# A gated cross-attention and FFN kernel laid out anew: x loaded twice, weights transposed ahead, nine unrolled blocks

## The chip, the cores and the metric

The kernel runs on one core of one Trainium2 chip. The metric is the device time of one execution in microseconds; the figure given is the median of three runs. A core has five engines that work side by side: TensorE (PE in the profile, with PEld for its weight loads), VectorE (DVE), ScalarE (ACT), GpSimd (POOL) and SyncE (SP), which here only issues DMAs.

## The reference

`x` is (4, 1024, 256), the context (4, 64, 256), W (256, 256), the three FFN weights are int32 with a scale of 1/127, 768 hidden.

```python
x = x + tanh(g_xattn) * xattn(layernorm(x), ctx, W, b)
x = x + tanh(g_ffn)   * ffn(layernorm(x), w_gate, w_up, w_down)

def xattn(ix, iother, W, b):
    ex, eother = ix @ W.T + b, iother @ W.T + b
    return softmax(ex @ eother.T) @ iother        # per batch, 64 context rows
def ffn(x, wg, wu, wd):                           # weights / 127
    return (silu(x @ wg.T) * (x @ wu.T)) @ wd.T
```

The scores are computed as `xn @ key_T + b_dot`, with `key_T = W^T (W ctx^T + b)` and `b_dot = b . (W ctx^T + b)` made once at the start.

## The kernel before

4096 rows of x are cut into 32 tiles of 128 rows, and these into 8 blocks of 4 tiles. A block is one **step** `k` of a pipeline that is written out by hand on each engine, with semaphores between them. Step `k` does the FFN of block `k`, the attention of block `k+1` and the scores of block `k+2`; the first layer norm works on block `k+3`. On each engine the instructions of a step run in the order written. Steps 0 to 3 stand in a hardware loop, steps 4 to 7 are written out.

- **TensorE** (`step`, L797 on, calls in this order): `gate_up(k, 0)`, `gate_up(k, 1)`, `transpose_probs(k+1)`, `gate_up(k, 2)`, `attend(k+1)`, `gate_up` 3 and 4, `t1(k+2)` (8 transposes of the normalised x, L661), `gate_up(k, 5)`, `score(k+2)` (L668), `down(k, 0..2)` (L720), `t2(k+1)` (8 transposes of the second normalised x, L696), `down(k, 3..5)`. A `gate_up(k, c)` is 8 fp16 matmuls of 512 columns: the activations are split in a high and a low fp16 half (`xhi`, `xlo`), each against the gate and the up weights, two chunks of the 256 inputs. It may start when the SiLU (L284) and the product (L505) of chunk `c-2` are done, since there are two PSUM banks of each. A `down(k, c)` is 8 matmuls of 256 columns with the halves `hhi`, `hlo` of the hidden values.
- **ScalarE**: per chunk the SiLU (L284) and the cast to `hhi` (L290); the copy of the transposed probabilities (L275), the copies of `xn1_T` (L263), `xhi` (L280), and four exponentials (L269), which need another function table than the SiLU: an `ACT_TABLE_LOAD` before the exponentials and another before the next SiLU.
- **VectorE**: `split_probs` (L478 to L484), per chunk the product `h_of` (L505), `norm_stats` (four `bn_stats`, L422) for each of two layer norms, `add_attention` (L491), `norm_factors` (16 tiny dependent operations on 128x8, L431 to L455, with a Newton inverse square root, for both layer norms at once), `normalise` (L462, four operations for each of the two layer norms), `row_max` (L470, L473), `x_low` (L499), `add_ffn` (L518).
- **GpSimd**: `h_low`: the low half `hlo = h32 - hhi` of each chunk (L400), which `down` waits for.
- **SyncE** loads x, 512 KB a block, at most four blocks ahead, and stores the outputs.

Before step 0, W, the context and the three FFN weights are loaded in their natural layout with rows of 1 to 3 KB, cast to fp16 (two on ScalarE, one on GpSimd), transposed on TensorE (L758, L768) and copied back by ScalarE (L314). In this document G is the moment at which the first `gate_up` of a step starts, and T the moment at which `t2` of the block that follows starts on TensorE.

## Time and profile before

| | |
|---|---|
| time, median of 3 runs (range) | 214.03 us (212.76 to 214.04) |
| span of the profiled execution | 210.0 us |
| TensorE busy | 183.0 us, 87% |
| VectorE busy | 172.3 us, 82% |
| ScalarE busy | 113.0 us, 54% |
| GpSimd busy | 62.7 us, 30% |
| granted TensorE clock, mean | 0.983 |
| DMA | 12.01 MB, 57 GB/s over the span |

The profiled execution has a span, from its first to its last instruction, of 210.0 us; its own time is not given apart from the three run times, which lie 2.8 to 4.0 us above the span. Busy time of TensorE counts matmuls from start to modelled end, and these overlap, so starts of successive matmuls are what shows its pace. An instruction that is shown as long may have been held up by another engine while it ran.

### The profile page before, as it was taken

What the parts mean: (1) busy time and instruction counts of PE and PEld (TensorE: products, weight loads), DVE (VectorE), ACT (ScalarE), POOL (GpSimd) and SP (SyncE); (2) the same over time, 40 slices, a digit from 0 to 9 for tenths busy, and PEclk for the clock granted to TensorE, in tenths of its full rate; (3) what the DMA queues carried; (4) which work ended last, traced back from release to release, by engine and by line L of the source; (5) the groups of instructions that cost most, each with busy time, mean ns of one, the idle gap of its engine ahead of it and who ended that gap; (6) DMA issues with size and microseconds to landing.
All of it is one profiled execution on the core that took longest, in us unless ns stands there. A gap on an engine that the chain in (4) does not pass through costs nothing.

```text
span 210.0 us, 3747 instructions
## 1 busy us (share of the span) xinstructions
PE 183.0 (87%) x1230; PEld 129.0 (61%) x1230; DVE 172.3 (82%) x474; ACT 113.0 (54%) x235; POOL 62.7 (30%) x60
## 2 busy tenths in 40 slices
PE   7880999996999979996999699969999799959990
PEld 6670984565765765685557566657658645844470
DVE  2999698889889988898889898898899899976340
ACT  2372559571875367544856295728753675334620
POOL 1109000444025321542045304440253214422640
PEclk9997599999999999999999999999999999999999
DMA  6798300000050005000220002000200020002002
GB/s 217 233 276 325 103 0 0 5 0 0 2 203 0 0 0 192 8 0 0 100 100 0 0 8 95 2 0 3 100 2 3 0 100 0 3 0 101 0 3 105
DMA packets 6112, 12.01 MB, mean 57 GB/s; under 512 B 976, under 2 KB 3792, under 8 KB 6096
## 3 DMA queue, kind: packets, MB, share of 16 engines
q1 hardware_dynamic: 5120, 11.40, 15.5%
q10 hardware_dynamic: 976, 0.40, 0.7%
q8 instruction: 9, 0.15, 0.3%
q14 instruction: 7, 0.06, 0.1%
HBM read 7.60 MB, written 4.19 MB: 56 GB/s over the span
## 4 chain that ended last, share of the span: by engine, by line
issue 64%; POOL 24%; DMA 6%; POOLq 2%; SPq 1%; DVE 1%; PE 0%; DVEq 0%
POOL hlo L400 22%; DMA ctx_m<-in_ctx 6%; DVE y_sb L518 1%; POOL wu L410 1%; POOLq L42 1%; POOLq L399 1%; POOL ctx_hi L406 1%; SPq L200 0%; SPq L215 0%; POOLq L412 0%; PE out_ps L720 0%; SPq L213 0%; SPq L211 0%; POOL ctx_lo L408 0%; DVEq L517 0%
## 5 line engine op out<-in xcount | busy, mean ns | idle before, releaser
L400 POOL TENSOR_TENSOR hlo<-h,hhi 128x512 f16<-128x512 f32 x48 | 56.1, 1171 | 125.8 <-ACT hhi L290 125.8
L284 ACT ACTIVATE silu<-gate_ps 128x512 f32<-128x512 f32 x48 | 28.7, 597 | 34.5 <-PE up_ps L707 34.4
L505 DVE SCALAR_TENSOR_TENSOR h<-up_ps,silu 128x512 f32<-128x512 f32 x48 | 33.0, 688 | 13.7 <-ACT silu L284 13.5
L720 PE MATMUL out_ps<-wd_T,hhi 128*128 128x256 f16 x186 | 41.6, 273 | 0.1
L720 PE MATMUL out_ps<-wd_T,hlo 128*128 128x256 f16 x186 | 41.6, 272 | 0.0
L290 ACT CAST hhi<-h 128x512 f16<-128x512 f32 x48 | 29.3, 611 | 20.0 <-DVE h L505 20.0
L707 PE MATMUL gate_ps<-xhi,wg_T 128*128 128x512 f16 x96 | 28.8, 380 | 0.5 <-ACT xhi L280 0.3
L462 DVE TENSOR_SCALAR xn<-xs,mean,rsqrt 128x256 f32<-128x256 f32 (+1 forms) x64 | 28.6, 511 | 0.1
L707 PE MATMUL gate_ps<-xlo,wg_T 128*128 128x512 f16 x96 | 28.6, 379 | 0.0
L707 PE MATMUL up_ps<-xlo,wu_T 128*128 128x512 f16 x96 | 28.6, 379 | 0.0
L707 PE MATMUL up_ps<-xhi,wu_T 128*128 128x512 f16 x96 | 28.5, 379 | 0.0
L422 DVE BATCH_NORM_STATS2 stats<-xs 128x6 f32<-128x256 f32 (+1 forms) x64 | 22.3, 411 | 3.4 <-DMA xs<-in_x 3.4
L720 PEld LDWEIGHTS out_ps<-wd_T,hhi 128*128 128x128 f16 x186 | 18.5, 99 | 2.5 <-POOL hlo L400 0.3
L720 PEld LDWEIGHTS out_ps<-wd_T,hlo 128*128 128x128 f16 x186 | 18.2, 98 | 2.3
L696 PE MATMUL att_ps<-ident,xn 128*128 128x128 f32 x64 | 8.7, 280 | 12.4 <-DVE xn L462 12.3
L280 ACT ACTIVATE xhi<-att_ps 128x512 f16<-128x512 f32 x16 | 8.7, 595 | 15.7 <-PE att_ps L696 15.7
L707 PEld LDWEIGHTS gate_ps<-xlo,wg_T 128*128 128x128 f16 x96 | 9.4, 98 | 11.5 <-DVE xlo L499 0.3
L668 PEld LDWEIGHTS att_ps<-key_T,xn_T 128*128 128x128 f32 x128 | 15.4, 192 | 1.7 <-issue 0.7
L707 PEld LDWEIGHTS up_ps<-xlo,wu_T 128*128 128x128 f16 x96 | 9.4, 98 | 11.2
L707 PEld LDWEIGHTS up_ps<-xhi,wu_T 128*128 128x128 f16 x96 | 9.4, 98 | 11.2
L696 PEld LDWEIGHTS att_ps<-ident,xn 128*128 128x128 f32 x64 | 6.9, 141 | 14.5 <-DVE xn L462 14.5
L668 PE MATMUL att_ps<-key_T,xn_T 128*128 128x64 f32 (+1 forms) x128 | 15.3, 273 | 0.3 <-ACT xn_T L263 0.2
(101 smaller groups left out, 264.5 us busy)
## 6 DMA issues: line engine op xcount, KB each, us to landing
xs<-in_x SPq DMA_DIRECT2D x8, 512.0 KB, 3.7
out_y<-y_sb SPq DMA_DIRECT2D x7, 512.0 KB, 2.6
wg_int<-in_L_ffn_w_gate SPq DMA_DIRECT2D x1, 768.0 KB, 10.9
wu_int<-in_L_ffn_w_up SPq DMA_DIRECT2D x1, 768.0 KB, 13.0
wd_int<-in_L_ffn_w_down SPq DMA_DIRECT2D x1, 768.0 KB, 14.2
ctx_m<-in_ctx SPq DMA_DIRECT2D x2, 256.0 KB, 11.2
W_nat<-in_L_xattn_W ACTq DMA_DIRECT2D x1, 256.0 KB, 4.1
out_y<-y_sb SPq DMA_DIRECT2D x1, 256.0 KB, 3.2
```

The lines of the kernel that those rows point to most:

```text
L42: with ExitStack() as stack:
L280: nc.scalar.mul(xhi[:, c], att_ps[c][:], LN_SCALE).then_inc(xhi_ready, 1)
L284: nc.scalar.activation(silu[:, c % 2], gate_ps[c % 2][:], ACT.Silu, scale=1.0 / (LN_SCALE * QUANT)).then_inc(gate_free, 1)
L290: nc.scalar.copy(hhi[:, c], h32[:, c]).then_inc(hhi_ready, 1)
L400: nc.gpsimd.tensor_tensor(hlo[:, c], h32[:, c], hhi[:, c], ALU.subtract).then_inc(hlo_ready, 1)
L422: last = nc.vector.bn_stats(stats[:, w, j], x_tile(k, j))
L462: last = nc.vector.tensor_scalar(dst[:, j], x_tile(k, j), mean[:, w, j:j + 1], rsqrt[:, NEWTON, w, j:j + 1], ALU.subtract, ALU.mult)
L505: nc.vector.scalar_tensor_tensor(out=h32[:, c], in0=up_ps[c % 2][:], scalar=H_SCALE / (LN_SCALE * QUANT), in1=silu[:, c % 2], op0=ALU.mult ...
L668: last = mm(att_ps[0][:, j * M:(j + 1) * M], xn1_T[:, c, j * P:(j + 1) * P], key_T[:, c, bass.ds(batch * M, M)], start=(c == 0), stop=(c = ...
L696: last = nc.tensor.transpose(att_ps[c][:, j * P:(j + 1) * P], xn2[:, j, c * P:(c + 1) * P], ident[:])
L707: last = mm(bank[:], w_T[:, d, c * P:(c + 1) * P], half[:, d], start=(n == 0 and i == 0), stop=(n == 1 and i == DC - 1))
L720: last = mm(bank[:, (j % 2) * D:(j % 2 + 1) * D], half[:, c, j * P:(j + 1) * P], wd_T[:, c], start=(c == 0 and n == 0 and first), stop=(c ...
```

## The change

**Layouts.** The inputs come to the kernel laid out anew: x in the order of the tiles, x once more transposed (`x_T`), the context transposed, W both ways with b and the two gates appended, and the three FFN weights transposed; all as 128 contiguous rows. So the transposes of x, W, context and weights on TensorE and their copies on ScalarE go. GpSimd now casts all three weights to fp16 (two halves each). All loads are issued at the start, with no wait between them; x is loaded twice, 8.4 MB in all.

**First layer norm.** The scores are computed from raw `xT`. The mean is taken out by the keys: W is centred (`W_cen = 2 W - row sum of half means`, on GpSimd, with statistics by VectorE) and the keys are scaled by 0.5. The inverse deviation is applied to the scores in `row_max`, which now is one operation per tile (L418) where it was one per block.

**Second layer norm.** `normalise` moves from VectorE to ScalarE, as `Identity(scale * x + bias)` with scale `rsqrt` and bias `shift = -mean * rsqrt`, each a pointer to one value per partition. `norm_factors` gets a 17th operation for `shift`.

**Blocks.** Nine blocks of 2, 4, 4, 4, 4, 4, 4, 4, 2 tiles, all steps written out. The first layer norm's statistics are taken two blocks ahead. `down` chunks 0 to 3 stand ahead of `t2`, where it was 0 to 2.

```diff
+BLOCK_TILES = (2, 4, 4, 4, 4, 4, 4, 4, 2)
+MAX_TILES = 4
+BLOCK = MAX_TILES * P
...
+            def load_x(k):
+                lo, n = FIRST[k], BLOCK_TILES[k]
+                sp.dma_start(xs[:, lo * D:(lo + n) * D], x[bass.ds(lo * P * D, n * P * D)].rearrange("(p f) -> p f", p=P)).then_inc(x_in[k], 16)
+
+            def load_xT(k):
+                lo, n = FIRST[k], BLOCK_TILES[k]
+                sp.dma_start(xT[:, lo * D:(lo + n) * D], x_T[bass.ds(lo * P * D, n * P * D)].rearrange("(p f) -> p f", p=P)).then_inc(xT_in[k], 16)
+
+            sp.dma_start(ctx_T[:].rearrange("p c m -> p (c m)"), ctx_T_in).then_inc(ctxT_in, 16)
+            load_x(0)
+            load_xT(0)
+            sp.dma_start(wg_int[:], w_gate).then_inc(wg_in, 16)
+            sp.dma_start(wu_int[:], w_up).then_inc(wu_in, 16)
+            load_xT(1)
...
+            for k in range(NB):
+                next1, next2 = k + 1 < NB, k + 2 < NB
                 silu_gate(k, 0)
                 silu_gate(k, 1)
                 h_high(k, 0)
@@ -359,32 +306,24 @@
                 h_high(k, 2)
                 silu_gate(k, 4)
                 h_high(k, 3)
-                if next2:
-                    copy_t1(k + 2)
                 silu_gate(k, 5)
                 h_high(k, 4)
+                if next1:
+                    normalise(k + 1, k + 3)
                 h_high(k, 5)
                 if next1:
                     x_high(k + 1)
                 if next2:
                     exp_scores(k + 2)
 
...
+
+            def split_ctx(b):
+                cols = slice(b * D, (b + 1) * D)
+                nc.gpsimd.tensor_copy(ctx_hi[:, cols], ctx_m[:, cols]).then_inc(ctx_hi_done, 1)
+                pool.wait_ge(ctx_hi_done, b + 1)
+                nc.gpsimd.tensor_tensor(ctx_lo[:, cols], ctx_m[:, cols], ctx_hi[:, cols].bitcast(F32), ALU.subtract).then_inc(ctx_split, 1)
 
             def h_low(k, c):
+                n = BLOCK_TILES[k] * P
                 pool.wait_ge(hhi_ready, 6 * k + c + 1)
-                nc.gpsimd.tensor_tensor(hlo[:, c], h32[:, c], hhi[:, c], ALU.subtract).then_inc(hlo_ready, 1)
-
-            pool.wait_ge(b_in, 16)
+                nc.gpsimd.tensor_tensor(hlo[:, c, 0:n], h32[:, c, 0:n], hhi[:, c, 0:n], ALU.subtract).then_inc(hlo_ready, 1)
+
+            pool.wait_ge(WT_in, 16)
             for c in range(DC):
-                nc.gpsimd.tensor_copy(b_rep[:, c], b_col[:, c:c + 1].broadcast_to([P, P])).then_inc(b_rep_set, 1)
-            pool.wait_ge(ctxm_in, 32)
-            nc.gpsimd.tensor_copy(ctx_hi[:], ctx_m[:]).then_inc(ctx_split, 1)
-            pool.wait_ge(ctx_split, 1)
-            nc.gpsimd.tensor_tensor(ctx_lo[:], ctx_m[:], ctx_hi[:].bitcast(F32), ALU.subtract).then_inc(ctx_split, 1)
+                nc.gpsimd.tensor_copy(b_rep[:, c], W_T[:, B_COL + c:B_COL + c + 1].broadcast_to([P, P])).then_inc(b_rep_set, 1)
+            pool.wait_ge(w_mean, 1)
+            for c in range(DC):
+
+                nc.gpsimd.tensor_scalar(W_cen[:, c], W_nat[:, c], 2.0, w_sum[:, c:c + 1], ALU.mult, ALU.subtract).then_inc(W_centred, 1)
+            pool.wait_ge(ctxm_in[0], 16)
+            pool.wait_ge(ctxm_in[1], 16)
+            split_ctx(0)
+            pool.wait_ge(wg_in, 16)
+            for d in range(DC):
+                nc.gpsimd.tensor_copy(wg_T[:, d], wg_int[:, d * HID:(d + 1) * HID]).then_inc(wg16_ready, 1)
             pool.wait_ge(wu_in, 16)
...
-                v.tensor_scalar(mean[:, half], mean_sum[:, half], 0.5, None, ALU.mult).then_inc(ln_math, 1)
+                v.tensor_scalar(mean[:, half], mean_sum[:, half], -0.5, None, ALU.mult).then_inc(ln_math, 1)
...
-            def normalise(k, dst, m, w, ready):
-
-                dve.wait_ge(ln_math, LN_OPS * (m + 1))
-                for j in range(TILES):
-                    last = nc.vector.tensor_scalar(dst[:, j], x_tile(k, j), mean[:, w, j:j + 1],
-                                                   rsqrt[:, NEWTON, w, j:j + 1], ALU.subtract, ALU.mult)
-                last.then_inc(ready, 1)
+                dve.wait_ge(ln_math, n + 7 + 3 * NEWTON)
+                v.tensor_tensor(shift[:, half], mean[:, half], rsqrt[:, NEWTON, half], ALU.mult).then_inc(ln_math, 1)
 
             def row_max(a, batch):
-
+                n = BLOCK_TILES[a]
+                dve.wait_ge(ln_math, LN_OPS * (batch + 1))
                 dve.wait_ge(s_done, a + 1)
-                bd = b_dot[:, bass.ds(batch * M, M)].unsqueeze(1).broadcast_to([P, TILES, M])
-                nc.vector.tensor_tensor(scores[:], att_ps[0][:, 0:TILES * M].rearrange("p (j m) -> p j m", j=TILES),
-                                        bd, ALU.add).then_inc(s_added, 1)
+                for j in range(n):
+                    b = batch_of(a, j)
+                    last = v.scalar_tensor_tensor(out=scores[:, j], in0=att_ps[0][:, j * M:(j + 1) * M],
+                                                  scalar=rsqrt[:, NEWTON, 0, j:j + 1], in1=b_dot[:, b * M:(b + 1) * M],
+                                                  op0=ALU.mult, op1=ALU.add)
+                last.then_inc(s_added, 1)
                 dve.wait_ge(s_added, a + 1)
-                nc.vector.tensor_reduce(neg_max[:], scores[:], AX.X, ALU.max, negate=True).then_inc(max_ready, 1)
+                v.tensor_reduce(neg_max[:, 0:n], scores[:, 0:n], AX.X, ALU.max, negate=True).then_inc(max_ready, 1)
...
+                n = BLOCK_TILES[k] * P
+                dve.wait_ge(gate_free, 6 * k + c + 1)
+                v.scalar_tensor_tensor(out=h32[:, c, 0:n], in0=up_ps[c % 2][:, 0:n], scalar=H_SCALE / (LN_SCALE * QUANT),
+                                       in1=silu[:, c % 2, 0:n], op0=ALU.mult, op1=ALU.mult).then_inc(up_free, 1)
...
+            v.memset(ones_col[:], 1.0).then_inc(ones_set, 1)
+            v.memset(stats[:].rearrange("p a j s -> p (a j s)"), 1.0).then_inc(stats_set, 1)
+            dve.wait_ge(W_in, 16)
+            for c in range(DC):
+                v.bn_stats(w_stats[:, c], W_nat[:, c]).then_inc(w_bn, 1)
+            dve.wait_ge(w_bn, DC)
+            v.tensor_tensor(w_sum[:], w_stats[:, :, 1], w_stats[:, :, 4], ALU.add).then_inc(w_mean, 1)
+            dve.wait_ge(stats_set, 1)
             dve.wait_ge(x_in[0], 16)
             norm_stats(0, 0)
             norm_factors(0, slice(0, 1), 1)
-            normalise(0, xn1, 0, 0, xn1_ready)
+            dve.wait_ge(tanh_done, 1)
+            v.tensor_scalar(out_coef[:], g_tanh[:, 1:2], 1.0 / (H_SCALE * QUANT), None, ALU.mult).then_inc(coef_done, 1)
+            dve.wait_ge(bdot_copied, 1)
+            row_max(0, 0)
+            split_probs(0)
             dve.wait_ge(x_in[1], 16)
             norm_stats(1, 0)
             norm_factors(1, slice(0, 1), 2)
-            dve.wait_ge(bdot_copied, 1)
-            row_max(0, 0)
-
-            dve.wait_ge(t1_done, 2)
-            normalise(1, xn1, 1, 0, xn1_ready)
-            dve.wait_ge(tanh_done, 1)
-            nc.vector.tensor_scalar(out_coef[:], g_tanh[:, 1:2], 1.0 / (H_SCALE * QUANT), None, ALU.mult).then_inc(coef_done, 1)
-            split_probs(0)
-            dve.wait_ge(x_in[0], 32)
-            norm_stats(2, 0)
             add_attention(0)
             dve.wait_ge(x1_ready, 1)
             norm_stats(0, 1)
-            norm_factors(2, slice(0, 2), 4)
-            normalise(0, xn2, 2, 1, xn2_ready)
-            row_max(1, 0)
+            row_max(1, 1)
+            norm_factors(2, slice(1, 2), 3)
             x_low(0)
-            normalise(2, xn1, 2, 0, xn1_ready)
             dve.wait_ge(coef_done, 1)
             dve.wait_ge(bdot_copied, 2)
...
-            def step(k, i, par, batch2, next1, next2, next3, bn_count):
+            bn_count = 3
+            for k in range(NB):
+                next1, next2 = k + 1 < NB, k + 2 < NB
                 if next1:
                     split_probs(k + 1)
                 h_of(k, 0)
-                if next3:
-                    dve.wait_ge(x_in[1 - par], 16 * (i + par) + 32)
+                if next2:
+                    dve.wait_ge(x_in[k + 2], 16)
                 h_of(k, 1)
-                if next3:
-                    norm_stats(k + 3, 0)
+                if next2:
+                    norm_stats(k + 2, 0)
                 elif next1:
-                    largest_weight(0 if next2 else 2)
+                    largest_weight(2)
                 else:
                     find_wide_weights()
                 h_of(k, 2)
@@ -585,315 +531,219 @@
                     norm_stats(k + 1, 1)
                 h_of(k, 4)
                 if next1:
-                    norm_factors(k + 3, slice(0 if next3 else 1, 2), bn_count)
+                    bn_count += 2 if next2 else 1
+                    norm_factors(k + 3, slice(0 if next2 else 1, 2), bn_count)
                 h_of(k, 5)
-                if next1:
-                    normalise(k + 1, xn2, k + 3, 1, xn2_ready)
                 if next2:
-                    row_max(k + 2, batch2)
+                    row_max(k + 2, k + 3)
                 if next1:
                     x_low(k + 1)
                 else:
                     dve.wait_ge(wide_sum, 1)
-                    nc.vector.tensor_copy(wide_flag[:], att_ps[0][0:1, 0:1]).then_inc(flag_set, 1)
-                if next3:
-                    normalise(k + 3, xn1, k + 3, 0, xn1_ready)
-                elif next2:
-                    largest_weight(1)
-                add_ffn(k, i, par, Y_BANKS if next1 else LAST_Y_BANKS)
-
-            with dve.Fori(0, LOOPS) as i:
-                for par in range(2):
-                    step(2 * i + par, i, par, i + 1, True, True, True, 4 * i + 2 * par + 6)
-            for k in range(2 * LOOPS, BLOCKS):
-                bn_count = sum(a + 3 < BLOCKS for a in range(k + 1)) + sum(a + 1 < BLOCKS for a in range(k + 1)) + 4
-                step(k, k // 2, k % 2, k // 2 + 1, k + 1 < BLOCKS, k + 2 < BLOCKS, k + 3 < BLOCKS, bn_count)
+                    v.tensor_copy(wide_flag[:], att_ps[0][0:1, 0:1]).then_inc(flag_set, 1)
+                if k in (NB - 4, NB - 3):
+                    largest_weight(k - (NB - 4))
+                add_ffn(k)
...
-            def t1(a, after_attention=True):
-
-                if after_attention:
-                    pe.wait_ge(x1_ready, a)
-                pe.wait_ge(xn1_ready, a + 1)
-                for c in range(DC):
-                    for j in range(TILES):
-                        last = nc.tensor.transpose(att_ps[c][:, j * P:(j + 1) * P], xn1[:, j, c * P:(c + 1) * P], ident[:])
-                    last.then_inc(t1_done, 1)
-
-            def score(a, batch):
-                pe.wait_ge(t1_copied, 2 * a + 2)
-                for j in range(TILES):
+            def score(a):
+                pe.wait_ge(xT_in[a], 16)
+                for j in range(BLOCK_TILES[a]):
+                    b = batch_of(a, j)
                     for c in range(DC):
-                        last = mm(att_ps[0][:, j * M:(j + 1) * M], xn1_T[:, c, j * P:(j + 1) * P],
-                                  key_T[:, c, bass.ds(batch * M, M)], start=(c == 0), stop=(c == DC - 1))
+                        at = (FIRST[a] + j) * D + c * P
+                        last = mm(att_ps[0][:, j * M:(j + 1) * M], xT[:, at:at + P],
+                                  key_T[:, c, b * M:(b + 1) * M], start=(c == 0), stop=(c == DC - 1))
                 last.then_inc(s_done, 1)
...
             def gate_up(k, c):
-                pe.wait_ge(gate_free, 6 * k + c + 1)
-                pe.wait_ge(up_free, 6 * k + c + 1)
+                w = BLOCK_TILES[k] * P
+                if 6 * k + c >= 2:
+                    pe.wait_ge(gate_free, 6 * k + c - 1)
+                    pe.wait_ge(up_free, 6 * k + c - 1)
```

How TensorE's end of a step moves. Before (all steps but the last two), from the fifth `gate_up` on; `xn` is the normalised x, `key_T` the keys, `wd_T` the down weights:

```order
L707 MATMUL up_ps<-xlo,wu_T 128x512 x2
L658 REGISTER_ALU
L661 MATMUL att_ps<-ident,xn 128x128 x8
L700 REGISTER_ALU
L707 MATMUL gate_ps<-xhi,wg_T 128x512 x2
L707 MATMUL up_ps<-xhi,wu_T 128x512 x2
L707 MATMUL gate_ps<-xlo,wg_T 128x512 x2
L707 MATMUL up_ps<-xlo,wu_T 128x512 x2
L665 ISA
```

After the change, the same place of step 1:

```order
L622 MATMUL up_ps<-xlo,wu_T 128x512 x2
L622 MATMUL gate_ps<-xhi,wg_T 128x512 x2
L622 MATMUL up_ps<-xhi,wu_T 128x512 x2
L622 MATMUL gate_ps<-xlo,wg_T 128x512 x2
L622 MATMUL up_ps<-xlo,wu_T 128x512 x2
L580 MATMUL att_ps<-key_T,xT 128x64 x8
L635 MATMUL out_ps<-wd_T,hhi 128x256
```

The eight transposes of the first normalised x are gone, and the scores follow the sixth `gate_up` directly.

How ScalarE's end of a step moves. Before, from the fifth SiLU on:

```order
L284 ACTIVATE silu<-gate_ps 128x512
L289 REGISTER_ALU
L290 CAST hhi<-h 128x512
L262 ISA
L263 COPY xn_T<-att_ps 128x512
L262 REGISTER_ALU
L263 COPY xn_T<-att_ps 128x512
L284 ACTIVATE silu<-gate_ps 128x512
L289 REGISTER_ALU
L290 CAST hhi<-h 128x512
L289 REGISTER_ALU
L290 CAST hhi<-h 128x512
```

After, in step 1:

```order
L255 ACTIVATE silu<-gate_ps 128x512
L261 CAST hhi<-h 128x512
L255 ACTIVATE silu<-gate_ps 128x512
L261 CAST hhi<-h 128x512
L242 ACTIVATE xn<-xs,shift,rsqrt 128x256 x4
L261 CAST hhi<-h 128x512
L250 ACTIVATE xhi<-att_ps 128x512 x2
L230 ACT_TABLE_LOAD
L230 ACTIVATE probs,prob_sum<-scores,neg_max 128x64 x4
L255 ACT_TABLE_LOAD
```

The two copies of the transposed x are gone; the four operations of `normalise` stand between the fifth and the sixth cast. The table loads stand where they stood, two in each step.

## Rows read from the trace of the kernel before

**Rows 1.** Windows of two steps: engine busy us (instructions), clock, DMA share, GB/s.

```profile
78.00:100.35 22.35, 20.69 (x142) 14.42 (x140) 20.05 (x56) 13.28 (x28) 7.04 (x6) 1.00 0.13 47
...
145.05:167.40 22.35, 20.74 (x143) 14.48 (x141) 20.23 (x51) 13.33 (x28) 7.05 (x6) 1.00 0.06 25
```

**Rows 2.** Timeline of TensorE in one step: start, us, engine, line, operation, [idle <-releaser].

```profile
100.69 0.59 PE L707 MATMUL gate_ps<-xhi,wg_T 128*128 128x512 f16 x2
...
104.58 0.59 PE L707 MATMUL gate_ps<-xhi,wg_T 128*128 128x512 f16 x2
...
110.72 1.04 PE L661 MATMUL att_ps<-ident,xn 128*128 128x128 f32 x8
...
111.59 0.59 PE L707 MATMUL gate_ps<-xhi,wg_T 128*128 128x512 f16 x2
...
113.32 1.89 PE L668 MATMUL att_ps<-key_T,xn_T 128*128 x16
...
119.49 1.09 PE L696 MATMUL att_ps<-ident,xn 128*128 128x128 f32 x8 [1.65 <-DVE xn L462]
...
120.42 0.27 PE L720 MATMUL out_ps<-wd_T,hhi 128*128 128x256 f16 x1
```

**Rows 3.** Timeline of VectorE in the same step.

```profile
112.33 0.95 DVE L431 TENSOR_TENSOR mean_sum<-stats 128x8 f32<-128x8 f32 x1
...
114.81 1.07 DVE L452 SCALAR_TENSOR_TENSOR rsqrt_res<-rsqrt_sq,var_eps 128x8 f32<-128x8 f32 x1
...
116.52 0.17 DVE L455 SCALAR_TENSOR_TENSOR rsqrt<-rsqrt_res,rsqrt 128x8 f32<-128x8 f32 x1
...
117.22 2.21 DVE L462 TENSOR_SCALAR xn<-xs,mean,rsqrt 128x256 f32 x4
```

**Rows 4.** Timeline of GpSimd in the same step.

```profile
112.10 1.16 POOL L400 TENSOR_TENSOR hlo<-h,hhi 128x512 f16<-128x512 f32 x1 [0.57 <-ACT hhi L290]
114.70 1.16 POOL L400 TENSOR_TENSOR hlo<-h,hhi 128x512 f16<-128x512 f32 x1 [1.44 <-ACT hhi L290]
```

**Rows 5.** Timeline of ScalarE in the same step and into the next.

```profile
110.92 0.60 ACT L284 ACTIVATE silu<-gate_ps 128x512 f32<-128x512 f32 x1 [0.62 <-PE up_ps L707]
...
121.28 1.28 ACT L269 ACT_TABLE_LOAD   x1
...
125.33 0.60 ACT L284 ACTIVATE silu<-gate_ps 128x512 f32<-128x512 f32 x1
```

**Rows 6.** Groups by line and form, ScalarE: shapes, count, busy us, mean ns of one.

```profile
L296 ACT ACTIVATE eo_T<-gate_ps,b_col 128x64 f32<-128x64 f32 x2 | 0.5, 309 | 2.0 <-DMA b_col<-in_L_xattn_b 2.0
...
L318 ACT COPY ctx_T<-att_ps 128x256 f32<-128x256 f32 x1 | 0.4, 372 | 0.0
...
L308 ACT COPY b_dot<-up_ps 128x64 f32<-128x64 f32 x1 | 0.2, 232 | 0.0
```

**Rows 7.** Timeline of all engines before the first step.

```profile
4.32 1.41 DVE L422 BATCH_NORM_STATS2 stats<-xs 128x6 f32<-128x256 f32 x4 [3.38 <-DMA xs<-in_x]
...
19.05 1.53 POOL L410 CAST wu<-wu_int 128x1536 f16<-128x1536 int32 x1
...
19.29 1.57 DVE L480 TENSOR_TENSOR probs_hl<-probs,probs_hl 128x256 fp32r<-128x256 f32 x1
...
31.66 1.09 PE L696 MATMUL att_ps<-ident,xn 128*128 128x128 f32 x8
```

**Rows 8.** Windows in the first 25 us.

```profile
15.00:20.00 5.00, 0.18 (x2) 0.00 (x0) 4.96 (x7) 1.90 (x10) 4.44 (x3) 0.85 0.98 389
```

**Rows 9.** Windows around the fall of TensorE's clock.

```profile
19.00:25.00 6.00, 4.09 (x25) 4.03 (x26) 4.06 (x10) 2.72 (x4) 1.57 (x2) 0.50 0.42 147
```

**Rows 10.** Group by line, VectorE's product of SiLU and up: shapes, count, busy us, mean ns.

```profile
L505 DVE SCALAR_TENSOR_TENSOR h<-up_ps,silu 128x512 f32<-128x512 f32 x48 | 33.0, 688 | 13.7 <-ACT silu L284 13.5
```

**Rows 11.** Timeline of the last step: TensorE at its start, VectorE at its end.

```profile
188.31 0.59 PE L707 MATMUL gate_ps<-xhi,wg_T 128*128 128x512 f16 x2
...
204.56 0.48 DVE L518 SCALAR_TENSOR_TENSOR y_sb<-att_ps,out_coef,xs 128x256 f32<-128x256 f32 x1
```

663 lines of the change are left out of this document (287 added, 376 removed).

## The prediction, made before the changed kernel had run

> **What bounds the kernel now.** The windows by step come first: a step of four tiles takes 22.35 us, the same inside the hardware loop and where it is written out [rows 1]. So writing out the rest removes nothing from a step. TensorE is the engine to follow. Its timeline shows where the step goes, from G (first `gate_up`): 3.89 us for two `gate_up` and the transposed probabilities, 6.14 for `gate_up` 2 to 4 with `attend`, 0.87 for `t1`, 1.73 for the last `gate_up`, then 6.17 to T [rows 2]. Of these 6.17, three `down` chunks are 2.62 (three more fill the 2.62 from the end of `t2` to the next G, 0.87 each), the scores 1.7, and the rest, 1.8, is an idle stretch that ends with VectorE's `normalise`. So a step is 20.5 us of TensorE's work and 1.8 of waiting for one chain: SiLU 4, product 4, `norm_factors`, product 5, `normalise`.
>
> VectorE's rows show how long that chain is. The first operation of `norm_factors` takes 0.95 us and a later one 1.07, against 0.17 for its neighbour [rows 3]; GpSimd's `hlo` runs from 112.10 to 113.26 and from 114.70 to 115.86, and both slow operations end as it ends [rows 4]. A VectorE operation with both inputs in SBUF waits for GpSimd. The four `normalise` took 2.21 for the same reason.
>
> **A full step after the change.** Removed from TensorE: `t1`, 0.87. Its own work is then 22.35 - 1.82 - 0.87 = 19.66 us. Two chains now have to fit under that.
>
> *From T to `gate_up` 2.* ScalarE turns from `xhi` to the exponentials at T + 1.79, and the next SiLU starts 4.05 later, behind two table loads and four exponentials, at T + 5.84 [rows 2, 5]. SiLU 0.60 and the product 0.69 [rows 5, 10] bring `gate_up` 2 to T + 7.2 with handovers. Before, G was T + 3.55 and this was hidden: `gate_up` 2 was due at T + 7.44. Now only two `down` chunks stand behind `t2`, G is T + 2.67, and it is due at T + 6.56. A stall of 0.65 us appears where there was none.
>
> *From `gate_up` 2 to the next T.* `gate_up` 2 to 4 with `attend` 6.14, 0.20 to the start of SiLU 4 [rows 2, 5]: T + 13.55. From there `norm_factors` ended 5.77 later (116.69 - 110.92) [rows 3, 5]. It keeps both hold-ups: the cast and `hlo` of chunk 3 hang on SiLU 4, and the sixth `gate_up` comes 0.87 sooner, so `hlo` 4 does as well, still inside the 17 operations. The added `shift` is 0.2. Product 5 no longer lies between. End: T + 19.5. Then `normalise` on ScalarE, which is free there. No row shows a 128x256 operation with two pointers. A plain 128x256 copy takes 0.37; at 64 columns the form with one pointer takes 0.309 and the plain copy 0.232 [rows 6], so a pointer costs 0.08. Two make 0.53, and with 0.09 overlap (two of 0.60 started 0.50 apart) four take 1.9. Bounds: 1.2 with no cost for the pointers, 2.2 as long as VectorE's held-up group. I take 1.9, since the rows 6 show a cost for one. T' = T + 21.5. TensorE would be ready at T + 20.3 (7.2 + 6.14 + 1.73 + 1.73 + four chunks 3.5), so it stands idle 1.2. Check: 19.66 + 0.65 + 1.2 = 21.5. With the bounds: 20.8 to 21.9.
>
> The Trainium skill, page "ScalarE: Activation LUTs", section "What ACT_TABLE_LOAD costs", gives 186 ns + 0.833 ns per column, about 93 ns more for each pointer operand and the same overlap. By it four `normalise` are an estimated 2.06 us and the step 21.7, six steps 1 us more than in my sum. It speaks against the move to ScalarE as rows 6 do.
>
> So the step gains 0.85 us, not the 2.7 that a TensorE never kept waiting would gain: the wait at T shrinks from 1.8 to 1.2, and a new one of 0.65 appears at `gate_up` 2. VectorE, which loses both `normalise` groups of its 20.05 (2.21 and an estimated 1.4 for the one that is not held up) [rows 1, 3] and gains under 1 (a `row_max` operation per tile), is not the bound.
>
> **Before the first step.** T was 31.66 [rows 7]. Transposes and copies go, and loads come as long rows: the early 389 GB/s at full share came with rows of 3 to 4 KB [rows 8], so block 1's x (4.4 MB in) lands near 13 us. Loads are not what is waited for; VectorE's string is. From the first data near 5: statistics of W and `w_sum` 0.9, of block 0 0.7, factors 2.9 (17 by 0.17 and handovers), `row_max` 0.9, exponentials 0.7, `split_probs` 0.5, statistics of block 1 1.4 [rows 7], factors 2.9, attention added 0.8, statistics 0.7, scores of block 1 on TensorE 2.0 at full clock and 3.5 at half, `row_max` 1.35, factors 2.9, two `normalise` 1.0: 20.3 with the scores at 2.7. GpSimd meanwhile casts three weights where it cast one, 1.53 each, and such a cast held a VectorE operation for 1.57 that takes 0.42 free [rows 7]. W centring, one context split and the casts are 6.5 us of GpSimd, of which about half falls on VectorE's string: 3.4 (1.5 to 5.5). T of block 0 is 5.3 + 20.3 + 3.4 = 29.0 (27 to 31).
>
> **Step 0, two tiles of FFN but four tiles of everything else.** VectorE binds: its 20.05 of a step, less 3.6, less 3.3 (half of products, `x_low`, `add_ffn`), plus 0.6 is 13.8. Waits for `xhi`, for SiLU 0 behind the table load and, as TensorE's clock stood at 0.50, the lower of its two levels (1.2 GHz), from 19 to 25 us [rows 9], behind 5 us with 0.18 of work [rows 8], and a pause as long comes here, for `gate_up` 0 and 1 at half pace: 3.0. T of block 1 is 16.8 later, 45.8.
>
> **Six steps** of 21.5: 129.0. T of block 7 is 174.8.
>
> **Step 7** has two exponentials (0.7 less), half an `attend`, two `normalise` (1.0): T + 6.55, + 1.73 + 0.48 + 3.46 + 0.20, + 5.97, + 1.05 = 19.5. The chain, not TensorE's 16.8, sets it. Then `down` 5 waits for cast and `hlo` of chunk 5 behind `normalise` (0.60 + 1.16 [rows 4]): G is 2.7 later, 197.0.
>
> **Step 8**, two tiles: a `gate_up` is 0.87, but each waits for SiLU and product of the chunk two back (0.16 + 0.42 + 0.43 and handovers), pitch 1.0: 6.0. SiLU, product, cast, `hlo` 2.2, last `down` 1.0, last add 0.5. From there to the end of the span 5.0, as now (205.04 to 210.0 [rows 11]). 14.7; the whole last step was 21.7.
>
> **Sum:** 29.0 + 16.8 + 129.0 + 19.5 + 2.7 + 14.7 = 211.7 us of span, against 210.0. Against the median 214.03 the profiled span has 4.0 around it; kept, the time is **215.7 us**. The nine blocks cost more than they give: a short first block still needs a full round of the chain, and the pipeline has one round more.
>
> **Rivals.**
>
> *A: the chain fits, faster.* If `normalise` takes 1.2 and one of GpSimd's two hold-ups falls outside `norm_factors`, whose timing shifts by 0.87, the wait at T is gone: a step is 19.66 + 0.65 = 20.3, six are 7.2 less, step 7 loses 1.5, and the time is 207.0; with one of the two alone 211. For it: TensorE loses 0.87 of work for certain. Against: rows 3 and 4 show both hold-ups in every full step, and rows 6 the pointer's price. 0.25.
>
> *B: slower, through the start.* The point is whether GpSimd's casts and the half clock fall on the string before step 0 in full. All 6.5 us on VectorE give 3 more; scores, `t2` and the first four `gate_up` at half clock another 1.5; the time is 220. For it: one string with no cover, and 1.57 for 0.42 was seen. Against: GpSimd also waits for loads, which leaves gaps. 0.2.
>
> *C: the loads.* 12 MB asked for at once keep the queues full to 33 us and instruction fetches go the same way; a late landing of block 1's x at 20 us adds 3 to 4: 219. Rows 7 and 8 show no such wait at full share. 0.05.
>
> *The forecast* holds the remaining 0.5, with 213 to 218 from its bounds.
>
> **Numbers.** About 1% (2.1 us) is what a measurement can tell from no change: faster is under 211.9, slower over 216.2. Faster: A 0.22 and the lower edge of the forecast 0.04. Slower: B and C 0.25 and a third of the forecast's half, 0.14. The range 208 to 220 leaves out the stronger half of A and the end of B.
>
> **What would show it.** Pitch of steps 1 to 6 by windows: 21.5 (20.3 means A). Idle before `gate_up` 2 near 0.65, released by the SiLU; idle before `t2` near 1.2, released by ScalarE, no longer by VectorE. `normalise` 0.53 each. T of block 0 at 29, of block 1 at 46. TensorE's clock at its lower level before step 0. The forecast is wrong if the chain from SiLU 4 to T is not 7.9 us, or if step 7 takes TensorE's 16.8.

## The result: slower by 4%

The changed kernel takes 221.25 us (median of 4 runs, 220.94 to 222.23) against 213.69 us of the kernel before beside it (4 runs, 212.76 to 214.04): ratio 1.039, 95% interval 1.034 to 1.045. The forecast was 215.7 us with a range of 208 to 220, and it gave 0.39 to slower, 0.35 to the same and 0.26 to faster: wrong, the time is above the range. In some of its executions the kernel before takes longer at a lower granted clock (212.8 to 216.8 us at 0.927 to 0.974, against 209.6 to 212.5 us at 0.974 to 0.990); the ratios below leave most of these out, but the four beside the change all lie in the slower range, so its 1.039 may well be too small (e1_warm, 3 us faster by its median, has 1.041).

The windows from T to T, and the two last stretches, answer to [rows 1]. The columns are the window, its length, the busy time (instructions) of TensorE, its weight loads, VectorE, ScalarE and GpSimd, then the granted clock, DMA share and GB/s. Changed kernel:

```profile
33.23:50.82 17.59, 13.73 (x96) 11.09 (x96) 13.26 (x46) 8.64 (x20) 6.67 (x11) 0.84 0.02 7
50.82:72.54 21.72, 19.29 (x125) 12.52 (x125) 16.31 (x48) 14.07 (x30) 6.46 (x6) 1.00 0.04 13
...
159.40:181.40 22.00, 19.33 (x125) 12.41 (x125) 17.38 (x47) 14.29 (x30) 6.95 (x6) 1.00 0.06 25
181.40:202.33 20.93, 19.09 (x111) 11.79 (x111) 16.47 (x39) 12.47 (x24) 6.94 (x6) 0.92 0.06 25
202.33:218.80 16.47, 11.21 (x94) 8.55 (x94) 6.18 (x17) 5.28 (x15) 5.14 (x7) 0.93 0.14 50
```

A full step is 21.72 us instead of 22.35, so the steady state did get faster. The span, from the first to the last instruction of the profiled execution, is 8.8 us longer all the same (218.8 against 210.0). By marks: t2 of block 0 starts at 33.23 instead of 31.66 [rows 7], though it has two tiles in place of four; the eight steps up to t2 of the last block take 169.1 us where seven took 154.8 (31.66 to 186.50); and the end after it takes 16.5 where it took 23.5. That is +1.6, +14.3, -7.0. Up to the attention of block 0 on TensorE (`attend(0)`: 22.46 us, 23.06 before) the two kernels are level; what is lost before T of block 0 is lost behind it (10.77 us to T, 8.60 before).

The start, on TensorE (start, us, engine, line, operation, instructions, idle time before it and who ended that). In the order of the lines these are `keys(0)`, the scores of block 0, `context_out(1)`, `keys(1)`, the scores of block 1 and `t2(0)`:

```profile
9.26 1.97 PE L654 MATMUL gate_ps<-eo_T,W_cen 128*128 128x64 f32 x8 [3.48 <-POOL W_cen L352]
...
11.87 1.91 PE L580 MATMUL att_ps<-key_T,xT 128*128 128x64 f32 x8
13.58 2.87 PE L645 MATMUL out_ps<-ctx_T,W_T 128*128 128x192 f32 x8
17.27 2.93 PE L654 MATMUL out_ps<-eo_T,W_cen 128*128 128x192 f32 x8 [0.82 <-ACT eo_T L267]
...
24.49 3.02 PE L580 MATMUL att_ps<-key_T,xT 128*128 128x64 f32 x16 [1.32 <-DVE xs L441]
33.23 1.12 PE L607 MATMUL att_ps<-ident,xn 128*128 128x128 f32 x4 [5.72 <-ACT xn L242]
```

and the clock in the same stretch:

```profile
5.00:9.00 4.00, 0.78 (x7) 0.64 (x6) 2.93 (x15) 0.52 (x2) 2.17 (x3) 0.90 1.06 317
9.00:22.00 13.00, 11.83 (x42) 10.83 (x42) 5.98 (x29) 1.93 (x9) 6.01 (x9) 0.51 1.02 402
22.00:25.00 3.00, 1.22 (x9) 1.04 (x9) 2.69 (x13) 0.92 (x3) 0.00 (x0) 1.00 1.03 412
25.00:30.00 5.00, 2.51 (x14) 2.32 (x13) 2.12 (x13) 0.61 (x4) 0.00 (x0) 0.52 1.03 409
30.00:38.00 8.00, 4.52 (x20) 3.08 (x21) 3.93 (x18) 4.35 (x12) 0.00 (x0) 0.50 0.45 173
```

TensorE stood idle 3.48 us, waiting for the centred weight from GpSimd, and from then to 22 us it had the lower clock (1.2 GHz). `context_out(1)` takes 2.87 us where it took 1.52 in the kernel before, `keys(1)` 2.93 where it took 1.66. VectorE and ScalarE wait twice for it before the first probabilities are there:

```profile
13.93 0.48 DVE L418 SCALAR_TENSOR_TENSOR scores<-att_ps,rsqrt,b_dot 128x64 f32<-128x64 f32 x2 [3.35 <-PE att_ps L580]
...
16.49 0.73 ACT L267 ACTIVATE eo_T<-out_ps,W_T 128x192 f32<-128x192 f32 x2 [4.16 <-PE out_ps L645]
17.11 0.34 ACT L230 ACTIVATE probs<-scores,neg_max 128x64 f32<-128x64 f32 x1
```

The second wait is one of order. The row maxima were ready at 14.73 us, but on ScalarE the exponentials of block 0 (L230) stand behind the copy of `context_out(1)` (L267, `copy_eo(1)`); in the kernel before they stand ahead of it. Then VectorE (same columns):

```profile
17.91 0.42 DVE L428 CAST probs_hl<-probs 128x128 fp32r<-128x128 f32 x1 [3.18 <-ACT probs L230]
...
20.83 0.17 DVE L385 TENSOR_TENSOR mean_sum<-stats 128x4 f32<-128x4 f32 x1
...
23.56 0.88 DVE L441 SCALAR_TENSOR_TENSOR xs<-att_ps,attn_coef,xs 128x256 f32<-128x256 f32 x2
24.47 0.75 DVE L378 BATCH_NORM_STATS2 stats<-xs 128x6 f32<-128x256 f32 x2
28.04 0.86 DVE L418 SCALAR_TENSOR_TENSOR scores<-att_ps,rsqrt,b_dot 128x64 f32<-128x64 f32 x4 [2.81 <-PE att_ps L580]
...
29.27 0.15 DVE L385 TENSOR_TENSOR mean_sum<-stats 128x4 f32<-128x4 f32 x1
...
31.89 0.16 DVE L410 TENSOR_TENSOR shift<-mean,rsqrt 128x4 f32<-128x4 f32 x1
```

A whole string of norm factors for block 1 (20.83 to 23.6) stands between block 0's attention and its addition to x, and block 1's scores stand ahead of the factors that block 0's `t2` needs. In the kernel before, the string for block 1 ran at 11.2 to 13.8 us, one further string served block 2's first norm and block 0's second, and `row_max(1)` came behind it.

### The profile page after: what moved, and what is told of

It reads as the page before. It is cut to its first block, busy times and chain, and to the rows that moved or that the text cites. A ratio compares the mean times of both kernels' runs of the same rounds, so it can differ in the third digit from the quotient of the medians.

```text
span 218.8 us, 3331 instructions
## 1 busy us (share of the span) xinstructions
PE 182.4 (83%) x1161; PEld 128.1 (59%) x1161; DVE 153.6 (70%) x476; ACT 119.4 (55%) x257; POOL 69.3 (32%) x78
## 4 chain that ended last, share of the span: by engine, by line
DVE 35%; PE 30%; ACT 24%; issue 3%; DMA 2%; POOL 2%; POOLq 0%; ACTq 0%; DVEq 0%
PE gate_ps L622 9%; PE up_ps L622 8%; ACT xn L242 8%; DVE h L456 6%; DVE stats L378 5%; DVE rsqrt_sq L402 5%; ACT silu L255 4%; ACT probs L230 4%; ACT xhi L250 3%; ACT L255 3%; ACT L230 3%; PE att_ps L596 3%; DVE mean_sum L385 3%; PE att_ps L607 3%; DVE rsqrt_res L404 3%
## 5 line engine op out<-in xcount | busy, mean ns | idle before, releaser
L344 POOL TENSOR_TENSOR hlo<-h,hhi 128x512 f16<-128x512 f32 (+1 forms) x54 | 56.8, 1053 | 133.9 <-ACT hhi L261 133.8
L255 ACT ACTIVATE silu<-gate_ps 128x512 f32<-128x512 f32 (+1 forms) x54 | 29.1, 550 | 36.4 <-PE up_ps L622 36.4
L456 DVE SCALAR_TENSOR_TENSOR h<-up_ps,silu 128x512 f32<-128x512 f32 (+1 forms) x54 | 33.3, 626 | 19.3 <-ACT silu L255 19.3
L622 PE MATMUL gate_ps<-xhi,wg_T 128*128 128x512 f16 (+1 forms) x108 | 30.1, 360 | 4.7 <-DVE h L456 4.4
L261 ACT CAST hhi<-h 128x512 f16<-128x512 f32 (+1 forms) x54 | 30.4, 563 | 2.1 <-DVE h L456 2.1
L622 PE MATMUL up_ps<-xlo,wu_T 128*128 128x512 f16 (+1 forms) x108 | 30.1, 361 | 0.0
L622 PE MATMUL gate_ps<-xlo,wg_T 128*128 128x512 f16 (+1 forms) x108 | 30.1, 361 | 0.0
L622 PE MATMUL up_ps<-xhi,wu_T 128*128 128x512 f16 (+1 forms) x108 | 30.0, 360 | 0.0
L378 DVE BATCH_NORM_STATS2 stats<-xs 128x6 f32<-128x256 f32 x64 | 22.5, 411 | 0.0
L635 PEld LDWEIGHTS out_ps<-wd_T,hhi 128*128 128x128 f16 x192 | 19.5, 102 | 4.0 <-POOL hlo L344 1.3
L580 PEld LDWEIGHTS att_ps<-key_T,xT 128*128 128x128 f32 x128 | 17.3, 211 | 2.4 <-DVE xs L441 1.5
```

The lines of the kernel that those rows point to most:

```text
L255: nc.scalar.activation(silu[:, c % 2, 0:n], gate_ps[c % 2][:, 0:n], ACT.Silu, scale=1.0 / (LN_SCALE * QUANT)).then_inc(gate_free, 1)
L261: nc.scalar.copy(hhi[:, c, 0:n], h32[:, c, 0:n]).then_inc(hhi_ready, 1)
L344: nc.gpsimd.tensor_tensor(hlo[:, c, 0:n], h32[:, c, 0:n], hhi[:, c, 0:n], ALU.subtract).then_inc(hlo_ready, 1)
L378: last = v.bn_stats(stats[:, w, j], x_tile(FIRST[k] + j))
L456: v.scalar_tensor_tensor(out=h32[:, c, 0:n], in0=up_ps[c % 2][:, 0:n], scalar=H_SCALE / (LN_SCALE * QUANT), in1=silu[:, c % 2, 0:n], op0=A ...
L580: last = mm(att_ps[0][:, j * M:(j + 1) * M], xT[:, at:at + P], key_T[:, c, b * M:(b + 1) * M], start=(c == 0), stop=(c == DC - 1))
```

## The experiments

Each time stands beside a median of the kernel before taken with it. These medians moved from 210.99 to 213.69 us, so medians of two kernels from different rows of that column may differ by 1% for no reason of their own; the ratio with its interval says how sure a difference from the kernel before is. Differences under 1% are read from marks in the traces: T0 is the start of `t2` of block 0, T1 that of the next block, the pitch that of a full step.

| kernel | time (before, beside it) | ratio, 95% | T0 | T1 | pitch |
|---|---|---|---|---|---|
| the change | 221.25 (213.69) | 1.034 to 1.045 | 33.23 | 50.82 | 21.72 |
| e1_warm | 218.22 (213.06) | 1.030 to 1.053 | 32.06 | 47.73 | 21.71 |
| e2_order | 220.37 (213.06) | 1.036 to 1.068 | 30.81 | 48.82 | 21.72 |
| e3_eight | 217.75 (213.06) | 1.021 to 1.049 | 38.27 | 61.19 | 21.71 |
| e4_one_table, one run | 219.5 (213.06) | - | 33.25 | 51.39 | 20.98 |
| e5_joint | 217.32 (211.94) | 1.018 to 1.030 | 31.96 | 48.70 | 21.72 |
| e6_split_norm | 216.7 (211.94) | 1.017 to 1.026 | 33.34 | 49.83 | 21.26 |
| e7_w_first | 219.07 (211.94) | 1.029 to 1.038 | 31.22 | 48.16 | 21.72 |
| e8_all | 208.31 (211.94) | 0.979 to 0.994 | 25.52 | 41.50 | 21.26 |
| e9_act_order | 206.85 (210.99) | 0.968 to 0.986 | 23.81 | 41.00 | 21.25 |
| e10_eight_all | 204.58 (210.99) | 0.957 to 0.973 | 28.24 | 51.70 | 21.25 |
| e11_before_cold | 214.25 (210.99) | 1.008 to 1.016 | 32.59 | 53.37 | 22.35 |
| e12_norm_vector | 229.05 (210.99) | 1.081 to 1.092 | 32.72 | 49.87 | 22.6 to 23.6 |
| e13_order_only | 216.06 (211.93) | 1.016 to 1.035 | 27.18 | 45.83 | 21.72 |
| e14_clock_only | 215.34 (211.93) | 1.013 to 1.027 | 29.60 | 46.57 | 21.72 |
| e15_no_warm | 205.32 (211.93) | 0.964 to 0.977 | 28.46 | 53.00 | 21.26 |

### Four first edits

**e1_warm**

```diff
             context_out(0)
+            keep_warm(15)
             pe.wait_ge(W_centred, DC)
...
             score(1)
+            keep_warm(24)
             t2(0)
```

> The changed kernel with 15 transposes of the identity between the first context_out and keys, and 24 between score(1) and t2(0), where TensorE stands idle 3.5 and 5.7 us. Theory 1 (the late start is TensorE at half clock: granted 0.5 from 9 to 22 us and 26 to 38 us): keys, b_dot, score, context_out and keys of the rest take half as long, T of block 0 comes 3 to 5 us earlier (from 33.2 to 28 to 30), gate_up 0 and 1 run at full clock, the time is 4 to 6 us lower, 215.5 to 217.5 us. Rival (VectorE's string sets the start, the clock is a by-stander): T of block 0 within 1 us of 33.2, time 220 to 221.5.

T0 fell by 1.2 us and T1 by 3.1, the profiled span by 2.6 and the median by 3.0: between the two theories. TensorE's scores of block 0 came at 10.61 instead of 11.87, but it stood idle 4.72 us behind VectorE's string before the scores of block 1, and the clock fell there. The warm-up helped and did not reach the length of the stretch it would have had to cover.

**e2_order**

```diff
-            row_max(1, 1)
             norm_factors(2, slice(1, 2), 3)
+            row_max(1, 1)
```

> The changed kernel with norm_factors(2) ahead of row_max(1, 1), so that VectorE computes the factors while it now waits 2.8 us for the scores of block 1. If the start is one string of waits: T of block 0 is 2.5 to 2.8 us earlier (30.6) and the time 2 to 3 us lower, 218.5 to 219.3. Rival (the exponentials of block 1, which then come 2.7 us earlier or not, or the loads set the start): T of block 0 moves by under 1 us, time above 220.

T0 fell by 2.4 us, just under the expected range, and T1 by 2.0. Only about half of it is the order; the rest is the clock, which rose sooner in this execution, so that `score(1)` started at 23.27 and not at 24.49. The medians differ by 0.9 us and were not taken side by side, so the time confirms nothing by itself.

**e3_eight**

```diff
-BLOCK_TILES = (2, 4, 4, 4, 4, 4, 4, 4, 2)
+BLOCK_TILES = (4,) * 8
```

> The changed kernel with eight blocks of four tiles in place of nine of 2, 4 x7, 2 (the last block's outputs in banks as the kernel before had them). Theory (the ninth round of the pipeline is what the partition costs, since each round is bound by its chain of waits and not by its tiles): T of block 0 0.5 to 2 us later, seven pitches of 21.7 from T of block 0 to T of block 7, no tenth stage: the span is 33.2 + 1.5 + 7 x 21.7 + 23.5 = 210, time 212.5 to 213.5, 8 us less. Rival (the short blocks pay for themselves through an earlier start and a shorter end, about 7 us together): time within 2 us of 221.2.

A miss in size: 3.5 us by the medians and 2.0 by the profiled spans, not 8. T0 is 5.0 us later with the two tiles more, and the step saved gives 7 back. Beside the kernel before this is the fair comparison, block for block: T0 at 38.27 against 31.66, T1 at 61.19 against 52.44. Of the 8.8 us that the start and the first step lose, six faster steps return 3.2, and the end takes another 1.3.

**e4_one_table** (Exp in place of SiLU, so SiLU is left out and no table is loaded inside a step)

```diff
-                                     ACT.Silu, scale=1.0 / (LN_SCALE * QUANT)
+                                     ACT.Exp, scale=1.0 / (16 * LN_SCALE * QUANT)
```

> The changed kernel with the exponential in place of SiLU in the FFN, so the FFN's activation is left out and replaced by another; no function table is loaded inside a step. Theory (two chains in series, T to gate_up 2 and gate_up 2 to the next T): the wait ahead of gate_up 2 (0.57 us) goes, the one ahead of t2 (1.15) stays, pitch 21.7 falls to 21.1. Rival (the table loads are on the whole chain): pitch falls by 2.6 until TensorE's own 19.7 binds. Rival 2 (the loads are covered): pitch stays 21.7.

Pitch 20.98, by one profiled run: the 0.57 us of waiting before `gate_up` 2 is gone and the 1.14 before `t2` stays. So, as far as one execution shows, the two stalls are separate; the first belongs to the table loads, the second to the chain through the norm.

### The start and the chain, one edit each

**e5_joint**

```diff
-            norm_factors(1, slice(0, 1), 2)
             add_attention(0)
...
-            row_max(1, 1)
-            norm_factors(2, slice(1, 2), 3)
+            norm_factors(1, slice(0, 2), 3)
+            row_max(1, 1)
```

> The change with the norm factors of block 1's first norm and block 0's second norm worked out in one string of 17 instructions, behind add_attention(0) and ahead of row_max(1), as the kernel before has them; nothing else differs. Theory 'order on VectorE': block 0's second norm waits behind a string of its own for block 1 (20.8 to 23.6 us in the changed kernel) and behind block 1's scores (2.81 us of waiting for TensorE, then 1.3 us of work); one string saves both, 5 to 6 us of the 33.2 us at which the transposes of t2(0) start, so t2(0) at 27.5 to 28.5 us and a time of 214.5 to 216.5 us. Theory 'clock alone': TensorE's half clock sets the start, and t2(0) comes less than 1.5 us earlier (time 219.5 to 221.5).

T0 31.96, only 1.3 us earlier: by that mark this was the result of the theory "clock alone" (the time, 217.32, lies between the ranges of both). It was not that theory's evidence, though. TensorE still waited 4.74 us for ScalarE's `xn`, and on ScalarE `exp_scores(1)` stands ahead of `normalise(0)`; since `row_max(1)` now comes behind the factors, `normalise(0)` had to wait for block 1's exponentials. The edit took one queue out and put another in its place; e13 below takes both.

**e6_split_norm**

```diff
-                for j in range(BLOCK_TILES[a]):              # normalise, ScalarE
+                for j in range(BLOCK_TILES[a] // 2):
...
+                if next1:
+                    normalise(k + 1, k + 3)                  # the other half, VectorE
                 h_of(k, 5)
```

> The change with half of the tiles of normalise(k) on VectorE (0.35 to 0.4 us each there) and half on ScalarE (two take 1.09 us), side by side. Theory 'chain': a steady step is set by h_of(3), norm factors, normalise, t2, so the idle time before t2 of 1.14 us falls to about 0.1 to 0.3 us and the pitch from 21.72 to 20.7 to 20.9 us; time 213 to 215 us. Rival 'ScalarE or VectorE take it back': the two tiles on VectorE hold up h_of(5), so that the next step's gate_up waits longer (0.6 to 1.2 us more) and the pitch stays within 0.3 us of 21.72; time 219.5 to 221.5.

The pitch fell to 21.26, half of what was expected, and the time, 216.7, lies between the two ranges. TensorE in a step of it:

```profile
92.09 0.65 PE L617 MATMUL att_ps<-ident,xn 128*128 128x128 f32 x4 [0.16 <-ACT xn L242]
93.10 0.66 PE L617 MATMUL att_ps<-ident,xn 128*128 128x128 f32 x4 [0.36 <-DVE scores L425]
...
113.35 0.66 PE L617 MATMUL att_ps<-ident,xn 128*128 128x128 f32 x4 [0.16 <-ACT xn L242]
```

The wait of 1.14 us became 0.16, and behind it a new one appeared: the second half of `t2` overwrites the bank of the scores, which `row_max` now reads later, since two tiles and `h_of(5)` stand ahead of it.

**e7_w_first**

```diff
+                v.tensor_scalar(W_cen[:, c], W_nat[:, c], 2.0, w_sum[:, c:c + 1], ...)   # VectorE
-                nc.gpsimd.tensor_scalar(W_cen[:, c], ...)
...
             context_out(0)
+            context_out(1)
             pe.wait_ge(W_centred, DC)
...
             copy_eo(0)                                       # ScalarE
+            copy_eo(1)
...
-            copy_eo(1)
             exp_scores(0)
```

> The change with the centred weight W_cen computed on VectorE right after its row sums (about 0.35 us each where GpSimd took 1.1 us each) and with context_out(1) on TensorE ahead of keys(0), where TensorE was idle for 3.5 us. Theory 'clock': no idle stretch is left in front of keys(0), TensorE stays at full clock to the scores of block 0, which come at 10 to 10.5 us (13.9 in the changed kernel), and t2(0) starts 1 to 2.5 us earlier; time 217.5 to 220. Theory 'order on VectorE': scores of block 0 come as early, but the strings of VectorE behind them take the gain, t2(0) less than 1 us earlier.

The edit changes ScalarE's order too: the exponentials of block 0 no longer stand behind `copy_eo(1)`, as they did in the changed kernel from 14.73 to 17.11 us, and come at 13.34. T0 31.22, 2.0 us earlier. There is no idle stretch ahead of `keys(0)` any more and the clock is 1.00 to 15 us. Then TensorE waits 4.75 us for VectorE and the rest of the start is at 0.50 again.

**e8_all** joins e5, e6 and e7 and adds `keep_warm(6)` ahead of the transposes of probs and `keep_warm(10)` ahead of `t2(0)`.

> All three edits together (one string of norm factors, normalise split over two engines, W_cen on VectorE with context_out(1) early) and 6 + 10 transposes of the identity on TensorE where it would be idle before the transposes of probs and of t2(0). If the start and the chain are what the changed kernel lost, t2(0) starts at 24 to 26 us, the pitch is 20.7 to 20.9 us, and the time is 203.5 to 208 us, under both kernels. If something else bounds (loads: x of block 2 lands late; or TensorE at half clock again), the time is 210 us or more.

208.31 us, below the kernel before, T0 at 25.52. The three single edits had given 1.3, 0 and 2.0 us at T0; together, with 16 transposes added, they give 7.7. Each alone ran into a queue that another removes; the transposes are hardly part of it (e15 below). It ended 0.3 us above its range because the pitch is 21.26.

### Undoing parts

**e9_act_order** is e8 with

```diff
-            exp_scores(1)
             normalise(0, 1)
+            exp_scores(1)
```

> The kernel with all three edits and 16 transposes of the identity (208.31 us), with ScalarE's tiles of normalise(0) ahead of exp_scores(1). Theory 'order on ScalarE': there t2(0) waited 1.87 us for ScalarE, which stood in exp_scores(1) behind block 1's scores, while VectorE's own tile was done at 22.2 us; so t2(0) comes 1.5 to 2.5 us earlier, at 23 to 24 us, and the time is 206 to 207.3 us. Rival: exp_scores(1) is then late for split_probs(1), which stands ahead of h_of(0) on VectorE, and step 0 takes the gain back (under 0.5 us of gain in the time).

T0 fell by 1.7 us, T1 by 0.5: by the marks, the rival. The profiled spans are 206.0 and 206.1. The four times are 205.3, 205.5, 208.2 and 208.2 us and the trace is of one of the longer ones, so the time does not decide. The first `gate_up` found `xhi` late by 0.97 us, because the exponentials now stood between `t2` and `x_high(0)`. And T0 was held by what had been added to help:

```profile
21.68 2.34 PE L674 MATMUL att_ps<-ident 128*128 128x128 f32 x10
22.22 0.60 ACT L242 ACTIVATE xn<-xs,shift,rsqrt 128x256 f32<-128x256 f32 x1 [7.06 <-DVE shift L406]
...
23.81 1.06 PE L615 MATMUL att_ps<-ident,xn 128*128 128x128 f32 x4
```

`xn` was there at 22.82 us, but the ten transposes of the identity, at the lower clock (0.50 from 22 to 26 us), stood ahead of `t2(0)` until 23.8: 1.0 us.

**e10_eight_all** is e9 with eight blocks.

> The same with eight blocks of four tiles instead of nine (2, 4 x 7, 2). Theory 'a block has a fixed price': the first two tiles more before t2(0) cost 3 to 4 us there now, and the step saved gives back what eight blocks gave in the changed kernel (3.5 us net of 5 us at the start); time 1 to 4 us below the kernel with nine blocks, 202.5 to 206. Rival 'the short first block pays': with the start no longer held up by VectorE's order and TensorE's clock, nine blocks hide the start better, and eight are equal or up to 2 us slower.

204.58 us, ratio 0.965. Two tiles more before `t2(0)` cost 4.4 us (28.24 against 23.81), and the span is 3.1 us shorter. Its clock stays at its upper level for most of the start, and the step is as in e6. The granted clock in 40 slices of the span, in tenths of full speed, with that of the changed kernel below it in a block of its own:

```profile
PEclk9969985999999999999999999999999999999999
```

```profile
PEclk9755855999999999999999999999999996999997
```

**e11_before_cold**

```diff
-            keep_warm(5)
             pe.wait_ge(W_T_copied, 1)
             pe.wait_ge(ctx_T_copied, 1)
             context_out(0)
-            keep_warm(4)
```

> The kernel before without its 5 and 4 transposes of the identity around context_out(0) (the first 15 stay), which the change has left out too. Theory 'clock': TensorE gets half clock from about 8 us as in the changed kernel, and what leads to the scores of block 0 (keys, t1, b_dots, score at 11.85 us) takes 2 to 3 us more, of which VectorE's and GpSimd's waits behind it (probs split at 16.8 us, TensorE idle for 5.7 us before the transposes of probs) take 1 us or so; the time is 0.5 to 2 us above the kernel before. Rival 'hidden': GpSimd's casts hold VectorE's split of probs to 20.9 us whatever TensorE does, so the time is within 0.5 us of the kernel before.

T0 0.9 us later than in the kernel before, and every later T as well; ratio 1.012. The granted clock from 8 to 16 us was 0.79 where it was 1.00. The profiled span grew by 2.3 us, of which 1.4 lie behind the last `t2`, where the clock was lower (0.63 over the first 4.6 us). So nine small transposes that compute nothing were worth about 1 us at the start. The change dropped them.

**e12_norm_vector** moves `normalise` back to VectorE, behind `h_of(5)`.

```diff
                 h_of(k, 5)
+                if next1:
+                    normalise(k + 1, k + 3)      # all tiles, VectorE
```

> The change with normalise(k) moved back to VectorE, all four tiles, behind h_of(5) as the kernel before has it. Theory 'same chain': h_of(5) (0.6 us) and four tiles at 0.35 us end 2.0 us after shift, where ScalarE's four tiles end 2.1 us after it, so the idle time before t2 stays at 1.0 to 1.2 us and the pitch at 21.6 to 21.8 us; at the start one tile pair takes 0.7 us where ScalarE took 1.1 and waited for exp_scores(1), 1 to 1.5 us earlier; time 219.5 to 221. Rival 'VectorE is short': row_max, x_low and add_ffn come 1.4 us later, a wait before gate_up or the next probs grows, and the pitch goes to 22.2 us or more; time 223 to 226.

229.05 us: much worse than both theories. VectorE and GpSimd in one step of it, then the windows of three steps:

```profile
94.30 2.21 DVE L405 TENSOR_SCALAR xn<-xs,rsqrt,shift 128x256 f32<-128x256 f32 x4
...
116.32 0.68 DVE L453 SCALAR_TENSOR_TENSOR h<-up_ps,silu 128x512 f32<-128x512 f32 x1
116.92 2.21 DVE L405 TENSOR_SCALAR xn<-xs,rsqrt,shift 128x256 f32<-128x256 f32 x4
```

```profile
95.11 1.25 POOL L334 TENSOR_TENSOR hlo<-h,hhi 128x512 f16<-128x512 f32 x1 [3.17 <-ACT hhi L254]
...
117.73 1.24 POOL L334 TENSOR_TENSOR hlo<-h,hhi 128x512 f16<-128x512 f32 x1 [3.17 <-ACT hhi L254]
```

```profile
72.96:96.56 23.60, 21.72 (x132) 14.16 (x133) 19.48 (x55) 12.42 (x25) 7.04 (x6) 0.93 0.06 23
96.56:119.18 22.62, 20.22 (x132) 13.41 (x132) 19.43 (x55) 12.47 (x25) 7.02 (x6) 1.00 0.06 24
...
141.80:165.40 23.60, 21.73 (x132) 14.40 (x132) 19.40 (x55) 12.41 (x25) 7.04 (x6) 0.93 0.06 24
```

On VectorE the four tiles took 2.21 us and not 1.4, as before the change [rows 3], since GpSimd's `hlo` of the last chunk runs in the middle of them; the wait before `t2` is then 1.76 us (+0.6), and `t2` itself takes 0.3 us longer, since its second half waits for `row_max`. That accounts for 22.62. In four of the six steps TensorE's clock fell (mean 0.93), in the first after a wait of 3.20 us and in three after 1.76, which adds up to 1.0 us a step. So the move of `normalise` to ScalarE was the part of the change that paid: 0.9 us a step by the pitch and up to 1.0 more where the clock falls, 6.8 us of span in all. Without it the step would be longer than before the change (22.62 against 22.35), though `t1` is gone.

### Clock or order

**e13_order_only** is e5 with ScalarE's `normalise(0)` ahead of `exp_scores(1)`.

> The changed kernel with only the order of the vector and scalar work at the start changed: one string of norm factors behind add_attention(0) and ahead of row_max(1), and normalise(0) ahead of exp_scores(1) on ScalarE. TensorE's order, its warm-up and W_cen stay as the change has them. Theory 'order': the transposes t2(0) wait for xs + 0.75 + 3.2 + 1.1 us; with probs(0) as late as in the changed kernel (17.1 us) t2(0) comes at 29 to 30 us (33.2 there), time 217 to 218.5. Theory 'clock': below 1.5 us of gain at t2(0).

**e14_clock_only** is e7 with `keep_warm(36)` ahead of `score(1)` and `keep_warm(24)` ahead of `t2(0)`.

> The changed kernel with TensorE kept busy and nothing reordered on the chain of VectorE: W_cen on VectorE, context_out(1) ahead of keys(0), 36 transposes of the identity ahead of score(1) and 24 ahead of t2(0). Theory 'clock': the scores of block 1 (3.7 us at the lower level) and the first gate_ups (0.42 us per pair) run at the upper level; t2(0) at 28.5 to 30 us and step 0 takes 1.5 us less; time 214.5 to 216.5. Theory 'order': t2(0) stays at 30.5 or later since three strings of norm factors still stand behind one another, and only step 0 is shorter; time 217 to 219.

TensorE in the changed kernel, above, waited 5.72 us for `xn`; in e13 and in e14:

```profile
27.18 1.12 PE L606 MATMUL att_ps<-ident,xn 128*128 128x128 f32 x4 [1.57 <-ACT xn L242]
```

```profile
22.29 2.00 PE L579 MATMUL att_ps<-key_T,xT 128*128 128x64 f32 x16 [0.44 <-DVE xs L437]
...
29.60 0.71 PE L606 MATMUL att_ps<-ident,xn 128*128 128x128 f32 x4 [2.68 <-ACT xn L242]
```

e13 gained 6.0 us at T0 and 5.0 at T1, more than expected. Part of it is again the clock, which was back by 16 us there:

```profile
16.00:18.00 2.00, 1.18 (x7) 0.88 (x7) 0.00 (x1) 1.39 (x6) 0.17 (x1) 0.99 0.99 402
```

So `attend(0)` started at 20.62 and not at 22.46, which is 1.8 us. The other 4.2 lie behind `attend(0)` and are the order's. The 1.8 could only be kept because the order was mended: in e12, whose start has the order of the change, the clock was back as soon (0.88 from 16 to 18 us) and `attend(0)` came at 19.70, and T0 was 0.5 us earlier, for VectorE's string still ended at 22.74.

e14 is worth 3.6 and 4.3, but it is not the clock alone, as its name says: with e7 it has `W_cen` early and `exp_scores(0)` ahead of the wait for `context_out(1)`. Of the 3.6, 2.2 are there when `score(1)` starts (22.29 for 24.49), from these and the clock together, not taken apart. The other 1.4 lie between the start of `score(1)` and `row_max(1)`, where TensorE took 2.00 us for 3.02: that part is the clock's. Where only transposes were added (e1) T0 moved by 1.2.

With order, clock and `W_cen` together (e9) it is 9.4 and 9.8. Whether that is more than the single gains added up is not shown: e9 also has one of its two tiles of `normalise(0)` on VectorE (0.60 us in place of 1.09) and lost 1.0 us to its own transposes. Of the two theories neither had it alone.

**e15_no_warm** is e10 without its 16 transposes of the identity.

> The kernel with eight blocks and all edits (204.58 us) without its 6 + 10 transposes of the identity. Theory 'order is enough': with no string of VectorE in the way the idle stretches are short, and the time stays within 0.7 us of it. Theory 'clock': TensorE's clock falls again before the scores of block 1, score(1) and the first step's gate_ups take 1.5 to 3 us more, time 206 to 207.5.

T0 0.2 us later, T1 1.3, span 204.3 against 203.0; the ratios (0.970 and 0.965) can't tell them apart. The median, 0.7 us above that of e10, is between the two theories: with the order mended, transposes that compute nothing are worth about 1 us at most.

## Why the prediction was wrong

The span came out at 218.8 where the sum said 211.7. Term by term:

- **"Before the first step", 29.0, measured 33.23 (+4.2): the step that failed.** The sum let VectorE's string run on with TensorE and ScalarE hidden behind it, but for `scores` of block 1 at 2.7 us. Two waits in that string had no term, 5.7 us in all: 3.35 us for the scores of block 0, and 2.4 us (14.73 to 17.11) for `exp_scores(0)`, which the change had put behind `copy_eo(1)` on ScalarE. Behind them stand two things that were in the diff: the wait of `keys(0)` for `W_cen`, which moved behind statistics on VectorE and 2.28 us of GpSimd (I had counted it as GpSimd's load only), and the nine `keep_warm` transposes that were dropped. Together they left TensorE idle for 3.48 us and at its lower clock until 22 us. With TensorE kept busy, `W_cen` early and `exp_scores(0)` ahead, T0 is 29.60 (e14): in total the rest of the sum was nearly right, in part because errors cancel. The other part, 3.4 us for GpSimd holding up VectorE, was sized too high for the changed kernel: there one operation of `split_probs` took 0.80 us where its neighbour took 0.42, and hardly another was held, because late scores had moved VectorE's work behind the casts of the gate and up weights. At full speed (e14) the two took 0.79 and 0.80, a small one 0.60, and the string of block 1's factors 3.9 instead of 2.8: about 2 us. The order of the strings behind `attend(0)`, worth 4.2 us (e13), was in the sum as the change has it, and is no part of the error.
- **Step 0, 16.8, measured 17.59 (+0.8).** The half clock was forecast here, in this step, and was there (0.50 from 30 to 38 us).
- **Six steps of 21.5, measured 21.72 each but the last, 22.00 (+1.6).** The chain from SiLU 4 to T took 8.08 us (107.90 to 115.98) where 7.9 were forecast, and the stalls stood where they were forecast, TensorE in a step:

```profile
94.25 1.09 PE L607 MATMUL att_ps<-ident,xn 128*128 128x128 f32 x8 [1.14 <-ACT xn L242]
...
101.55 0.59 PE L622 MATMUL gate_ps<-xhi,wg_T 128*128 128x512 f16 x2 [0.57 <-DVE h L456]
...
115.98 1.09 PE L607 MATMUL att_ps<-ident,xn 128*128 128x128 f32 x8 [1.15 <-ACT xn L242]
```

  0.57 for 0.65 and 1.15 for 1.2. Both hold-ups of VectorE by GpSimd stayed, also as forecast (0.87 and 1.01 us, answering to [rows 3, 4]):

```profile
109.39 0.87 DVE L385 TENSOR_TENSOR mean_sum<-stats 128x8 f32<-128x8 f32 x1
...
110.99 1.01 DVE L402 TENSOR_TENSOR rsqrt_sq<-rsqrt 128x8 f32<-128x8 f32 x1
```

```profile
109.08 1.16 POOL L344 TENSOR_TENSOR hlo<-h,hhi 128x512 f16<-128x512 f32 x1 [0.56 <-ACT hhi L261]
110.82 1.16 POOL L344 TENSOR_TENSOR hlo<-h,hhi 128x512 f16<-128x512 f32 x1 [0.58 <-ACT hhi L261]
```

  The size of one term was off: `normalise` took 589 ns a tile and 2.07 us for four, not 0.53 and 1.9. [Rows 6] have only small shapes with pointers, and a difference of 0.08 us was read off between kinds that also differ otherwise.

```profile
L242 ACT ACTIVATE xn<-xs,shift,rsqrt 128x256 f32<-128x256 f32 x32 | 16.7, 589 | 26.7 <-DVE shift L410 26.7
```

  By the price in the Trainium skill, "ScalarE: Activation LUTs", section "What ACT_TABLE_LOAD costs", the estimate in the prediction was 2.06 and a step of 21.7. The trace agrees with both, and of the two values weighed there it was the better.
- **Step 7, 19.5, measured 20.93 (+1.4).** After 2.03 us of waiting for `xn`, TensorE's clock fell (0.62 from 181.4 to 185.0 us, 0.92 over the step); where the clock stayed up there (e5_joint) the step takes 20.27. That is 0.7; the other 0.8 is the chain, undersized.
- **2.7 and 14.7, measured 2.6 and 13.8 (-1.0).** The time around the span was 2.4 us and not 4.0 (-1.6): the 4.0 set the span of one execution against the median of others, and where time and span of one execution are both known, they lie 1.8 to 2.3 us apart.

In all 4.2 + 0.8 + 1.6 + 1.4 - 1.0 = 7.0 us of span, 1.6 less around it: 5.5 us of time.

Of the rivals, A (the chain fits) and C (loads) didn't happen. B, slower through the start, gave 220 and was the nearest, by half its mechanism: the lower clock fell on the string ahead of step 0, GpSimd's casts did not, so that its number came close is in part luck. B had been given 0.2. "A short first block still needs a full round of the chain" held: eight blocks were better by 2 to 3.5 us in both pairs (e3, e10).

What is still open: why e2, e12 and e13 got the upper clock back some 6 us sooner than the changed kernel, with the same order on TensorE up to there; how the 2.2 us that e14 gains ahead of `score(1)` divide between clock, `W_cen` and ScalarE's order; and how much of the gain of the start in e10 would hold in every execution. A mark of one profiled execution is uncertain by up to 2 us for that reason. Loads were not tried apart; in e14 `stats(1)` waited 0.91 us for x, so with the start mended they are the next bound there.

## What to carry to other kernels

Before a step repeats, a pipeline has a start in which each engine's queue is one string: write out for each engine what stands ahead of the first operation that the next engine waits for, and put work for the block after it behind. Such queues hide each other: with VectorE's mended alone T0 came 1.3 us earlier (e5), with ScalarE's as well 6.0 (e13, 1.8 of it through the clock). Test them together before dropping them. Work that only keeps TensorE busy stands in its queue like any other and can hold up what it was to help (e9: 1.0 us). Where an edit removes idle-looking work from TensorE, look at which wait takes its place, and price all that follows at both clock levels.

## What the runs showed of the hardware

- A wait of 1.14 us before `t2` never lowered the clock in the steady steps, nor one of 1.65 us in those of the kernel before; one of 1.76 us (e12) did in three of five steps, at the same place in the same program. One of 2.03 us before the last `t2` but one did in the changed kernel (TensorE's `down` matmuls 0.21 us apart in place of 0.11), in e1, e2 and e13, and not in e4, e5, e7 and e14.
- The length of the wait alone does not decide. Before `t2(1)` TensorE stood idle for 3.3 to 3.5 us in all eight of these. In the changed kernel, e1 and e2 the clock stayed up (1.00 over the 4 us behind it); in e4, e5, e7, e13 and e14 it fell (0.50 to 0.61).
- The kernel before waits 2.38 us before its last `t2`. In its own trace the clock stayed up behind it (1.00 over the next 4 us), in that of e11 it fell, and the end took 1.4 us more. Part of the spread of its times may lie there; that is not shown.
- After it had fallen, the clock stayed low through 13 us (9 to 22) in which TensorE was busy for 11.83, and rose only then; in e13, with the same order of work up to there, it was back by 16 us. The Trainium skill, "TensorE: Matmul & The Clock Gate", section "What's actually happening", says that the point of the transition varies by 500 ns either way. These traces agree that it varies, and by more (16 and 22 us).
- GpSimd's centring of a 128x256 weight took 1.15 us (2.28 for two), the same on VectorE 0.62 for two.
- The prediction put the 2.21 us of four `normalise` on VectorE down to both inputs lying in SBUF, as with the two held operations of `norm_factors`. But `normalise` has one tensor input, `xs`. It is held by GpSimd's `hlo` all the same: 2.21 us in e12 with `hlo` inside it, 1.38 in the kernel before at 30.22 us, where GpSimd was idle.
